# A recommendation tower: nine features picked by TensorE instead of ten, and the turns of gathered rows spread differently

**Trace summary.** How to read it: one execution, slowest core, us unless ns; L and a number is a source line. 1 busy time by engine, 2 the same in 40 slices (tenths; PEclk the granted TensorE clock), 3 DMA queues, 4 the chain that set the end, 5 groups by cost and what they waited for, 6 DMA issues and landing times.

```text
span 84.3 us, 1276 instructions; the slowest of 8 cores (80.0 to 84.3 us)
## 1 busy us (share of the span) xinstructions
PE 77.0 (91%) x454; PEld 68.5 (81%) x454; DVE 34.8 (41%) x92; ACT 30.1 (36%) x61; POOL 38.0 (45%) x73
## 2 busy tenths in 40 slices
PE   1989999999999999999993399999999979999981
PEld 1867788888888888888882387899999969998960
DVE  1689996495297000000001100238878735212131
ACT  4590000500291053002932220177878867111110
POOL 4588888878767847777044275850000000000000
PEclk9999999999999999999999965999999999999999
DMA  0999317476685786668498332432213116520000
GB/s 20 195 301 257 119 31 266 86 263 134 222 191 211 221 180 193 196 136 293 116 272 216 120 99 64 93 93 93 60 43 101 57 34 153 105 40 0 0 0 0
DMA packets 9044, 11.11 MB, mean 132 GB/s; under 512 B 5636, under 2 KB 6639, under 8 KB 9038
## 3 DMA queue, kind: packets, MB, share of 16 engines
q1 hardware_dynamic: 7870, 8.91, 34.8%
q0 software_dynamic: 1024, 2.10, 13.6%
q10 hardware_dynamic: 144, 0.03, 0.2%
HBM read 10.17 MB, written 0.87 MB: 131 GB/s over the span
## 4 chain that ended last, share of the span: by engine, by line
PE 39%; DMA 28%; POOL 22%; issue 7%; ACT 2%; DVE 0%
DMA rows<-gather_table,idx 25%; POOL rows L406 17%; PE gram_ps L481 16%; PE gram_ps L446 7%; POOL made L403 5%; PE layer_ps L497 5%; PE gram_ps L506 4%; DMA ids_in<-gather_ids 2%; PE layer_ps L491 2%; PE turn_ps L497 2%; PE gram_ps L515 1%; ACT turned L622 1%; ACT gram L603 1%; PE turn_ps L491 1%; PE turn_ps L457 1%
## 5 line engine op out<-in xcount | busy, mean ns | idle before, releaser
L406 POOL DMA_INDIRECT rows<-gather_table,idx x32 | 31.1, 972 | 8.7 <-POOL made L403 8.7
L446 PE MATMUL turn_ps<-one_hot,staged 128*128 128x256 f32 x104 | 25.7, 413 | 0.3 <-DMA staged<-tbl 0.3
L446 PEld LDWEIGHTS turn_ps<-one_hot,staged 128*128 128x128 f32 x104 | 21.6, 210 | 4.0 <-DMA staged<-tbl 0.6
L706 DVE TENSOR_SCALAR one_hot<-id_rows,row_of 128x512 f32<-128x512 f32 x44 | 17.8, 484 | 5.1 <-PE turn_ps L446 4.5
L446 PE MATMUL gram_ps<-one_hot,staged 128*128 128x256 f32 x72 | 17.8, 408 | 0.0
L446 PEld LDWEIGHTS gram_ps<-one_hot,staged 128*128 128x128 f32 x72 | 14.6, 206 | 2.3
L622 ACT COPY turned<-turn_ps 128x512 f32<-128x512 f32 (+2 forms) x7 | 6.2, 938 | 28.0 <-PE turn_ps L446 22.4
L481 PE MATMUL gram_ps<-turned 128*123 128x108 f32 x128 | 14.4, 272 | 0.6 <-ACT turned L622 0.6
L481 PEld LDWEIGHTS gram_ps<-turned 128*123 128x123 f32 x128 | 14.0, 188 | 0.9 <-ACT turned L622 0.7
L603 DVE COPY gram<-gram_ps 27x108 f32<-27x108 f32 x32 | 11.2, 349 | 5.0 <-PE gram_ps L481 3.4
L603 ACT COPY gram<-gram_ps 27x108 f32<-27x108 f32 x32 | 11.0, 344 | 3.4 <-PE gram_ps L481 3.0
(11 more groups left out here) (40 smaller groups left out, 31.9 us busy)
## 6 DMA issues: line engine op xcount, KB each, us to landing
staged<-tbl SPq DMA_DIRECT2D x6, 512.0 KB, 4.2
staged<-tbl SPq DMA_DIRECT2D x4, 640.0 KB, 4.4
wp<-w_pairs SPq DMA_DIRECT2D x3, 234.0 KB
rows<-gather_table,idx POOLq DMA_INDIRECT x32, 4.1
wd<-w_dense SPq DMA_DIRECT2D x2, 256.0 KB, 6.6
w2s<-w SPq DMA_DIRECT2D x4, 128.0 KB
gram_scratch<-gram SPq DMA_DIRECT2D x2, 169.0 KB
gram_scratch<-gram SPq DMA_DIRECT2D x1, 253.5 KB
```

What stands on the lines that cost most here:

```text
L406: nc.gpsimd.indirect_dma_start(rows[:, g, :], None, gather_table, bass.IndirectOffsetOnAxis(idx[:, g:g + 1], 0),).then_inc(gathered[g], 16)
L446: last = nc.tensor.matmul(ps[:, at * samples:(at + 1) * samples], staged[j % STAGES][0:pick_rows[j], t, :], one_hot(k)[0:pick_rows[j], t, ...
L706: last = nc.vector.tensor_scalar(one_hot(k)[0:tall, t], id_rows[0:tall, j0:j0 + count, :], row_of[tiles][0:tall, t:t + 1], None, ALU.is_equal)
```

**Timings so far.**

| | before |
|---|---|
| median of 3 runs | 85.44 us (85.06 to 86.47) |
| the profiled execution's own time | 86.08 us |
| its span, slowest core (core 0) | 84.3 us |
| spans of the 8 cores | 80.0 to 84.3 us |
| mean granted TensorE clock by core | 0.979 to 1.0 |
| TensorE matmul busy | 77.0 us (91%) |
| TensorE weight load busy | 68.5 us (81%) |
| GpSimd busy | 38.0 us (45%) |
| VectorE busy | 34.8 us (41%) |
| ScalarE busy | 30.1 us (36%) |
| DMA | 11.11 MB, mean 132 GB/s |

**Computes.**

```python
B, F, D = (2048, 26, 128)
e = jnp.stack([tbl_0[ids[:, 0]], ..., tbl_25[ids[:, 25]]], axis=1)
sd = jnp.einsum('bfd,bd->bf', e, r_dense_features)
ss = jnp.einsum('bfd,bgd->bfg', e, e)
iu, ju = jnp.triu_indices(F, k=1)
z = jnp.concatenate([r_dense_features, sd, ss[:, iu, ju]], axis=1)
h = jnp.concatenate([z, r_dense_features], axis=1)
h = jnp.maximum(h @ W_top1 + b_top1, 0.0)   # 607 x 512
h = jnp.maximum(h @ W_top2 + b_top2, 0.0)   # 512 x 256
y = h @ W_top3                              # 256 x 1
```

**Modification.**

`PICKED` goes from 10 to 9: one table of 1250 rows is no longer loaded and picked, and its feature becomes the 17th that is gathered. The odd feature is gathered by itself, in two DMAs of 128 samples (`gather_plan` gives those for `gathers % 4 == 1`); the others keep their 32 DMAs of 4 features by 32 samples. So the plan has 34 gathers, of 128 rows each: the odd feature's come first and eighteenth. The steps of turns become (0), (1..4), (5..8), (9..12), (13..16), (17), (18..21), (22..25), (26..29), (30..32), (33), in numbers of gathers. `TURNS_AFTER` puts five of them among the five steps of picks (before: seven of nine among six). The other six stand inside the chunks of grams: two in the fourth chunk, one each in the fifth and sixth, two in the seventh. The last step of picks has one feature, and the spreading of the ids handles an odd count.

```diff
-PICKED = 10
+PICKED = 9
...
-TURNS_AFTER = (0, 2, 1, 2, 1, 1)
+TURNS_AFTER = (0, 2, 1, 1, 1)
...
-                if j % 2:
+                if j % 2 or j == picks - 1:
                     last.then_inc(ids_spread, 1)
...
-                nc.scalar.copy(id_rows[:, 2 * k:2 * k + 2, :].rearrange("p j s -> p (j s)"),
-                               id_bank(k)[:, 0:2 * samples]).then_inc(id_rows_ready, 1)
+                end = min(2 * k + 2, picks)
+                nc.scalar.copy(id_rows[:, 2 * k:end, :].rearrange("p j s -> p (j s)"),
+                               id_bank(k)[:, 0:(end - 2 * k) * samples]).then_inc(id_rows_ready, 1)
```

**After the run.** The edit cost 5.8% of the run time.

The changed kernel takes 90.41 us (median of 4 runs, 90.22 to 90.62), the kernel before 85.95 us (median of 4 runs, 85.06 to 86.84). The ratio is 1.058, with a 95% interval of 1.033 to 1.083.

A forecast was written before the change was run, and what follows sets the result against it. TensorE on the slowest core was the bound, gathers the other limit: grams start 10.5 us earlier, less 1.4 (turns), 1.9 (ScalarE waits) and 0.9 (gather, weight), so span 84.3 becomes 78.0 and median 85.44 becomes 79.1 us, range 77.2 to 81.2.

The forecast's parts named there:

- what goes ahead of the grams: TensorE before the grams, slowest core: last pick (6.24 us) and a 2.60 us gather wait removed, grams start 10.5 us earlier.
- what the turns inside the grams cost: TensorE's stage of grams: 17 turns instead of 4, +1.4 us, and waits for ScalarE to empty turns, +1.9 us.
- 0.9 us had been allowed: TensorE in the grams: +0.9 us for a likely 0 to 2 us wait for the last gather and a late dense weight.
- The layers: Behind the grams: they keep their 14.3 us, from grams ending near 62.8 us to 77.1 us.
- the forecast added 1.1: From the slowest core's span to the median time: span 78.0 us, median 79.1 us.
- The last gather's landing: Gathers as the other limit: last one lands at 58.5 to 62 us, TensorE asks for it near 59.5.
- the low clock that followed a wait: TensorE's last pick, after the gather wait: 6.24 us at a lowered clock, against 4.48 us for the pick before; removed.
- The prediction's own way to come out slower: Gathers stay congested, one every 3 us, last lands near 70 us: 89 us; chance 0.01 for slower by over 2%.

**Why the prediction was wrong.**

The forecast was 79.1 us with a range of 77.2 to 81.2; the kernel takes 90.41.

**Right, within 2 us: what goes ahead of the grams.** It was said that without the tenth pick and the wait for a gather the grams start near 44.5 us instead of 54.98. They start at 44.5 to 46.3 us on the eight cores. The dense weights weren't late enough to hold them.

**Right in size, where nothing else interferes, within 1 us: what the turns inside the grams cost.** The stage of grams was to grow from 15.0 to 18.3 us, by 0.11 us for each turn and four or more waits of about 0.6 us for ScalarE. With the first store moved ahead, an undisturbed core took 19.2 us for it (45.60 to 64.8 us) and spanned 78.9 us; with the late gathers left out all cores spanned 76.9 to 79.7 us. The layers kept their time (14.1 us on core 1, from 74.3 to 88.4). Even without the harm below the forecast was too low: with the late gathers left out the profiled execution took 81.53 us. Its slowest core began the grams at 46.5 us instead of 44.5 and took 19.1 us for them instead of 18.3, and with no wait for a gather (0.9 us had been allowed) and layers of 14.1 us it spanned 79.7 us instead of 78.0. The time stood 1.8 us above that span, where the forecast added 1.1: it had set the span of one execution beside the median of others, and that execution's own time was 86.08 us, 1.8 above its span.

**Wrong: that the gathers bind the grams only through the rows that TensorE asks for.** The forecast took the last gather's landing as their only hold on the grams, and allowed 0 to 2 us for it. That landing was near 58.6 us on core 1 (issued at 55.06 us, median landing 3.5 us later) and nobody waited for it. Two other things tied to the gathers did the harm, and the main cause is the first. With the first store of grams issued early in both, the kernel took 90.31 us with its 17 late indirect gathers and 81.13 with plain loads of the same size in their place.

1. *While indirect gathers are in flight, the copies of grams on the four cores of one die start up to 9 us after the products they wait for, by the trace of the changed kernel.* On core 1 ScalarE and VectorE began the third unit at 57.91 us, which TensorE's records end at 48.9. TensorE runs out of gram banks, stands idle, and comes back at half clock. Over the stage of grams (46.1 to 74.2 us on core 1, against 45.6 to 64.9 us on core 0 of the kernel that issues the first store of grams ahead of the last three weight loads, a core without late copies) TensorE was idle for 7.7 us instead of 2.5 and busy for 20.4 instead of 16.8: 5.2 us of waiting and 3.6 us of lower clock are the 8.8 us by which one stage is longer. The changed kernel with its 17 late gathers left out and the weights loaded early took 81.19 us; with plain loads by GpSimd in their place, of the same bytes and somewhat faster, and the first store ahead, it took 81.13. With all gathers kept it took 90.31 with the first store ahead and 92.66 with the weights loaded early: the gathers do it, and neither the weights nor the bytes. What in a gather does it stays open.

2. *The first store of grams waits behind weight loads that wait for gathers.* SyncE runs its program in order. On cores 4 to 7 the ninth unit's copies waited 3.7 to 6.2 us for that store and TensorE 4.2 to 6.7 us. With the store put ahead of the last three loads, the die without late copies spanned 78.0 to 80.6 us, but the time was still 90.31 us, as the other die set it. This one could be read from the program and the rows: the last weight load waits for the 33rd gather, and the prediction moved the grams 10 us ahead of it without asking what else waits there.

The first could be suspected from the trace of before. On its core 5 TensorE had finished the first unit at 54.9 us, the last gather was issued at 55.8, and ScalarE's timeline reads:

```profile
57.34 4.77 ACT L603 COPY gram<-gram_ps 27x108 f32<-27x108 f32 x13 [2.69 <-PE gram_ps L481]
```

It was 2.5 us late and then caught up through 13 copies without a break. Cores 4 and 6 were late by up to 1.1 and 1.3 us, cores 0 to 3 not at all. That cost little, because the grams began when the gathers ended (first grams 50.7 to 55.0 us, last gathers issued 51.9 to 55.8 us). Under the picks there was little of it to read: on core 1 of the changed kernel the copies of picks and turns between 17 and 46 us all began within 0.5 us of their products, while gathers were in flight. In the traces of all eight kernels such a copy is late by more than that on three cores only, by 3.3 us at most. Picks and turns hand over seldom, the grams once each way for every unit of 0.86 us; that this makes the difference is not shown, as no run changed it. The prediction read cores 0 and 4 for TensorE's rows and no core for the lag between a unit and its copy.

**Missed too: the clock.** The forecast took the low clock that followed a wait as something the change removes. It came back with the new waits: the granted clock was 1.00 on core 1 from 46 to 50 us, 0.50 from 54 to 62, that is 1.2 GHz instead of 2.4, after TensorE had been busy for only 0.86 of the 4 us before:

```profile
46.00:50.00 4.00, 3.88 (x34) 3.76 (x35) 0.68 (x2) 1.30 (x3) 3.12 (x7) 1.00 0.61 150
50.00:54.00 4.00, 0.86 (x8) 0.69 (x7) 0.66 (x2) 0.66 (x2) 2.83 (x7) 0.95 0.35 86
54.00:58.00 4.00, 1.96 (x8) 1.73 (x8) 0.13 (x2) 0.13 (x2) 1.73 (x3) 0.50 0.42 87
58.00:62.00 4.00, 3.17 (x15) 3.20 (x16) 3.37 (x10) 3.73 (x12) 0.00 (x0) 0.50 0.39 78
```

(Columns: stretch, its length, busy time of TensorE's matmuls and weight loads, VectorE, ScalarE and GpSimd with instructions, granted clock, DMA share, GB/s.) The Trainium skill, "TensorE: Matmul & The Clock Gate", Part 1, describes this as a gate with two rates that follows how busy the array has been; the trace agrees, with 0.50 and 1.00.

**The prediction's own way to come out slower** named the gathers, but as congestion: 89 us by a last landing near 70 us. The time came out close to that by luck, as the gathers landed on time (within 3.9 us of their issue on core 1).

**The placing of the turns** is no way out at nine picks: with all turns ahead of the grams the kernel took 92.22 us, since TensorE then waited for the 34th gather and started the grams at 57.2 to 59.8 us.

**What to carry to other kernels.**

When a change moves a stage ahead of something, list everything that is tied to that something and not only the data the stage reads: here a store stood in one queue behind loads paced by gathers, and the copies went late while gathers were in flight. Read the lag between a producer's end and its consumer's start on every core before moving a stage into a stretch where it did not stand; here three cores of the trace of before had it by more than 1 us where the grams met the last gathers. Gathers over the picks went with hardly any lag, and the late gathers, which lie over the grams, cost 9.2 us; whether that holds for another kernel has to be measured there.

**What was unexpected of the hardware.**

- With indirect gathers in flight, copies that wait for TensorE's signal alone began late, by up to 10.8 us, on the cores of one die and on none of the other: cores 0 to 3 in the changed kernel's trace, cores 4 to 7 in those of the kernel before (up to 2.5 us) and of the changed kernel with its first store issued early (8.8 us) or its weights loaded early (10.8 us). ScalarE and VectorE were late by nearly the same amount each time.
- It takes the indirect gathers. Plain loads of 64 KB by GpSimd, through the same queue with the same 1088 packets, made none late; they also read consecutive rows and were issued faster (0.53 us each instead of 0.94), which these runs don't separate from the form. The Trainium skill, "DMA: Bandwidth & Descriptors", section "Why a DMA increments its semaphore by 16 and not by 1", states that a DMA issued by GpSimd posts an increment from all 16 engines whatever its shape. By that, both kernels post the same number of increments, so the number would not tell them apart; no run here counts them.
- Left open: what in an indirect gather does it, and why on one die. On the die with late copies the trace also holds fewer records of semaphores (1077 on core 1 against 1568 on core 6 in the changed kernel). With only 17 gathers one die had fewer too, and no late copy in the grams, so missing records alone don't go with late copies. Whether the taking of a profile has a part in it can't be told from these runs, so the times may hold a share of it. Nor do the records tell a signal that is sent late from a product that is finished late.
